# Second graph layer: twelve row gathers of a half-turn issued without waits for landings between them

## What was changed

The wait of each gather from the third on for the landing of the gather two before it is left out, with the semaphore increment that went with it (nothing waits on that semaphore). The waits ahead of the first gather of a half-turn, for its indices and for its buffer, stay, and so do the increments on landing and TensorE's waits for them.

```diff
                         e.wait_ge(s_gsum, h + 1)
                         e.sem_inc(s_gpace, 1)
                         for u in range(GP):
-                            if u > 1:
-                                e.wait_ge(s_grow[s][u % 2], i * 8 * GP + 16 * (u // 2))
-                                e.sem_inc(s_gpace, 1)
                             e.indirect_dma_start(grow[s][:, u, :], None, h1_d,
                                                  bass.IndirectOffsetOnAxis(ap=gidx[s][:, u:u + 1], axis=0))\
                              .then_inc(s_grow[s][u % 2], 16)
```

## The computation

```python
def _L1_gnn_ref(x, edge_index, W, b):
    n = x.shape[0]
    row, col = (edge_index[0], edge_index[1])
    neigh = jax.ops.segment_sum(x[row], col, num_segments=n)
    count = jax.ops.segment_sum(jnp.ones_like(col, dtype=x.dtype), col, num_segments=n)
    count = jnp.where(count == 0, jnp.asarray(1.0, x.dtype), count)
    neigh = neigh / count[:, None]
    x_aggr = jnp.concatenate([x, neigh], axis=-1)
    out = x_aggr @ W + b
    return jax.nn.relu(out)

edge_index = jnp.stack([src, dst])
h = jnp.maximum(_layernorm(x, axis=-1), 0.0)
x = x + _L1_gnn_ref(h, edge_index, L1_gnn_W, L1_gnn_b)
```

## The kernel as it stood

| | us |
|---|---|
| Median of 3 runs | 7971.08 (7969.11 to 7972.27) |
| Profiled execution, its own time | 7966.06 |
| Its span in the trace | 7964.3 |
| GpSimd busy, whole span | 5618.7 (71%) |
| VectorE busy, whole span | 5540.3 (70%) |
| TensorE busy, whole span | 4718.4 (59%) |
| ScalarE busy, whole span | 4139.3 (52%) |
| The 600 gathers of the change, busy | 576.4, first start at 2300.8, last at 3275.6 |

### One profiled run, no edit

The page is one execution under the profiler, slowest core; times in us unless marked ns, Lnnn a source line. Parts: engine busy times, 40 slices in busy tenths (PEclk is TensorE's granted clock), DMA queues, the critical chain, the costliest instruction groups (busy, mean ns, idle before and its releaser), DMA issues. The chain is left out here.

```text
span 7964.3 us, 124252 instructions
## 1 busy us (share of the span) xinstructions
PE 4718.4 (59%) x31076; PEld 3594.4 (45%) x31077; DVE 5540.3 (70%) x15828; ACT 4139.3 (52%) x10358; POOL 5618.7 (71%) x5198
## 2 busy tenths in 40 slices
PE   5988888888869999757777777777830000000001
PEld 2555544555448888646666666666720000000001
DVE  6999999999879999669999999998831111111111
ACT  4777777777647777445555555554332222222221
POOL 3888888888845655667777777773257777777776
PEclk9999999999979999756666666665555555555555
DMA  4444444444321111233333333332311111111111
GB/s 122 72 72 73 73 73 73 73 73 72 48 83 24 24 24 24 33 68 64 64 65 65 64 64 64 64 64 52 90 44 56 52 52 52 52 52 52 53 55 48
DMA packets 631345, 476.60 MB, mean 60 GB/s; under 512 B 521568, under 2 KB 537901, under 8 KB 621239
## 3 DMA queue, kind: packets, MB, share of 16 engines
q0 software_dynamic: 291520, 196.13, 17.9%
q1 hardware_dynamic: 337430, 272.89, 11.4%
q10 hardware_dynamic: 2304, 6.55, 0.2%
HBM read 293.20 MB, written 181.97 MB: 60 GB/s over the span
## 5 line engine op out<-in xcount | busy, mean ns | idle before, releaser
L966 POOL DMA_INDIRECT acc<-val,idx x1116 | 1722.8, 1544 | 396.6 <-issue 320.4
L2195 POOL DMA_INDIRECT tile_rows<-att_row_table,src_by_tile x1620 | 1530.1, 945 | 509.0 <-issue 491.7
L1237 POOL DMA_INDIRECT rows_l<-relation_table,idx x1612 | 1526.6, 947 | 508.7 <-issue 490.8
L739 PE MATMUL banks<-part 128*128 128x490 bf16 (+1 forms) x7440 | 1569.1, 366 | 218.0 <-DVE part L821 217.9
L1252 DVE TENSOR_TENSOR_SCAN sums_by_feature<-same_by_feature,banks 128x1728 f32<-128x1728 f32 x62 | 232.7, 3753 | 1788.7 <-ACT same_by_feature L1210 1788.7
L2965 PE MATMUL banks<-run,link 128*128 128x64 f32 x98 | 21.1, 421 | 2040.0 <-PEq L1198 2040.0
L2316 PE MATMUL banks<-tile_rows,prob 128*128 x4032 | 853.1, 379 | 537.6 <-DVE kept_l L2414 536.5
L739 PEld LDWEIGHTS banks<-part 128*128 128x128 bf16 x7440 | 694.4, 97 | 995.5 <-DVE part L821 280.1
L2316 PEld LDWEIGHTS banks<-tile_rows,prob 128*128 128x128 f32 x4032 | 768.0, 284 | 636.0 <-issue 636.0
L2965 PEld LDWEIGHTS banks<-run,link 128*128 128x128 f32 x98 | 21.0, 333 | 2040.7 <-issue 2040.7
L897 ACT ACTIVATE digit_distance<-iota_row,dst_digits_negated 128x128 bf16<-128x128 f32 (+1 forms) x3224 | 868.8, 357 | 2.1 <-ACT dst_digits_negated L886 0.2
(11 more groups left out here) (409 smaller groups left out, 10018.0 us busy)
## 6 DMA issues: line engine op xcount, KB each, us to landing
src_rows<-src_by_column SPq DMA_DIRECT2D x63, 1152.0 KB
piece_sums<-kept_l SPq DMA_DIRECT2D x252, 264.0 KB
running_sums<-run SPq DMA_DIRECT2D x62, 832.0 KB, 3.6
attr<-in_edge_attr SPq DMA_DIRECT2D x61, 624.0 KB, 3.7
tile_rows<-att_row_table,src_by_tile POOLq DMA_INDIRECT x1620
rows_l<-relation_table,idx POOLq DMA_INDIRECT x1612, 2.4
acc<-val,idx POOLq DMA_INDIRECT x1116, 3.1
gathered_rows<-h_table,gathered_index POOLq DMA_INDIRECT x600
```

The costliest lines, as they stand in the source:

```text
L739: last = e.matmul(ps[a][:, 0:ZW[a]], place0[(h * NZ + m) % 2][:, a, :], spread0[(h * NZ + m) % 2][n].rearrange("p b f -> p (b f)")[:, 0:ZW ...
L966: e.indirect_dma_start(acc_d[k], bass.IndirectOffsetOnAxis(ap=idx[h][:, r:r + 1], axis=0), val[h][:, r, :], None, compute_op=ALU.add).then ...
L1237: e.indirect_dma_start(gbuf[h][:, r, :], None, table, bass.IndirectOffsetOnAxis(ap=idx[h][:, r:r + 1], axis=0))\
L2195: e.indirect_dma_start(to, None, hx_d, bass.IndirectOffsetOnAxis(ap=src_col[:, t:t + 1], axis=0))\
```

## Timing with the edit

The kernel needs nearly the same time, 0.13% less.

The changed kernel takes 7961.55 us (median of 40 runs, 7954.93 to 7966.67) where the kernel before takes 7971.04 us (40 runs, 7965.27 to 7978.83). The ratio is 0.9987, with a 95% interval of 0.9983 to 0.9992: about 9.5 us less, small but clear of the noise.

The account below looks back on a forecast made before the run. The prediction took VectorE to bound the second layer's stage; GpSimd's savings counted nothing, the stretches stayed, and only the tail wait went: 7971 minus 2 us gives 7969 us, range 7958 to 7980 us.

Parts of the forecast that it names:

- VectorE bounds the stage, and GpSimd's freed time is worth nothing by itself: Second layer's stage: VectorE busy 199.65 of 200 us; the 4 us saved a half-turn are GpSimd's alone, which waits for indices instead.
- The wait at the tail goes, 2 us: After the last half-turn, TensorE's 2.08 us wait for the final rows goes, perhaps with a microsecond beside it.
- The sum of the stretches that gathers cause in VectorE's work stays, as their number does: VectorE instructions beside gathers: the number of gathers stays 600, so the summed stretches should stay, however spaced; no change in time.
- The price of one stretch, 0.20 us: VectorE instruction running beside a gather: 0.46 us where its neighbour took 0.26 us, so about 0.20 us for each gather.
- the slower side: 0.20 us doubled at each of 600 gathers costs VectorE 120 us, giving 8091 us; slower by over 0.2% had chance 0.06.
- That close succession might disturb VectorE more, the way to a slower time: Gathers in close succession disturb VectorE more than spaced ones: 120 us lost, 8091 us; slower by over 0.2% had chance 0.06.

## Afterwards

### Why the prediction came out as it did

The forecast was no change beyond 0.2%, at 7969 us with a range of 7958 to 7980 us. The time is 7961.55 us beside 7971.04 us, ratio 0.9987 (0.9983 to 0.9992). The verdict and the range held. The size did not: 2 us were forecast and 9.5 us came. That the range still held is in part luck, as nothing in the prediction bounded the term that moved.

**VectorE bounds the stage, and GpSimd's freed time is worth nothing by itself: right.** In the same 200 us in the middle of the stage VectorE is busy 199.65 us before and 198.65 us after. GpSimd's idle time moved from landings (40.6 us) to the next half-turn's indices (48.6 us).

**The wait at the tail goes, 2 us: right.** Before the change TensorE waited 2.08 us for the last rows; afterwards it does not wait, and the stretch from VectorE's last one-hot of gathered nodes to the stage's end shrank by 2.1 us.

**The sum of the stretches that gathers cause in VectorE's work stays, as their number does: wrong, and this is the step that failed.** The term was put at nothing because the number of gathers stays. The number stayed at 600, the cost of one did not. VectorE's hold-ups are read from the start of one instruction to the start of the next, against the same interval in a kernel without gathers, over 47 of the stage's 50 half-turns. The gathers held VectorE up for 44.1 us before (36.8 at their ends, 7.3 at their starts) and 34.2 us after (29.7 and 4.6). That fall of 9.9 us is the main cause of the measured gain. Drops of TensorE's clock gave 2.3 us of it back, and 0.5 us goes because VectorE catches up a few ns behind a hold-up and now does so less. So these half-turns became 7.1 us shorter; with the tail and the stage's start that makes the 9.4 us of the stage (7.14, 2.15 and 0.10 us).

The fall goes with the succession of the gathers. Before the change, the 237 gathers that GpSimd started after less than 0.4 us of idle time cost VectorE 62 ns each, and the other 326 cost 90 ns. In the changed kernel 543 of 566 start so, at 62 ns each.

What goes with the cost of one gather is where its end falls in the VectorE instruction that is running. In the kernel before, the changed one and four variants of them, an end at the usual place (230 to 239 ns after the instruction's start) held a low-digit one-hot up by 65 or 66 ns, and an end some 40 ns later, where a kernel had one, by 100 to 120 ns. For a code one-hot it is 60 to 63 and 82 to 86 ns. Before the change, with many gathers started by a landing, 46% of the ends in a one-hot fell at the late places; with gathers that follow each other every 1.25 us, 20% did. The function of place read from the kernel before gives 62.3 ns for the changed kernel's places, and 62.2 ns were measured. Two more parts of the 9.9 us are not in these means: the ends that hold VectorE up by over 20 ns became fewer (488 of 563 before, 438 of 566 after), and the hold-ups at starts fell by 2.7 us. Of the 7.1 us at the ends, about half is fewer hold-ups and about half cheaper ones.

This timeline of VectorE in the kernel before shows a late one:

```profile
2810.56 0.24 DVE L1416 TENSOR_SCALAR hot_src_lo<-columns_bf,codes 128x128 bf16<-128x128 bf16 x1
2810.73 0.49 DVE L1417 TENSOR_SCALAR hot_code<-columns_bf,codes 128x196 bf16<-128x196 bf16 x1
2810.91 0.34 DVE L1416 TENSOR_SCALAR hot_src_lo<-columns_bf,codes 128x128 bf16<-128x128 bf16 x1
2811.17 0.25 DVE L1417 TENSOR_SCALAR hot_code<-columns_bf,codes 128x196 bf16<-128x196 bf16 x1
```

```profile
2810.24 0.94 POOL L1363 DMA_INDIRECT gathered_rows<-h_table,gathered_index  x1 [1.06 <-DMA gathered_rows<-h_table,gathered_index]
```

The gather runs from 2810.24 to 2811.18 us. The low-digit one-hot that starts at 2810.91 is followed by the next instruction 0.26 us later, at the gather's end, where 0.16 us is the rule.

**The price of one stretch, 0.20 us: too large, by more than double.** It was read from the busy times of two neighbours, 0.46 and 0.26 us. Busy times of overlapping instructions do not add: above, the instruction of 0.49 us delays nothing, as its successor starts 0.18 us after it, on time. From start to start one gather cost 78 ns before the change (44.1 us over 564 gathers in those half-turns) and 60 ns after it (34.2 over 566). At 78 ns for each of the 600, the slower side would have been priced at some 47 us rather than 120.

**That close succession might disturb VectorE more, the way to a slower time: the opposite happened,** and not because waits are harmful. With gathers held up by waits on VectorE's own progress the kernel took 7957.89 us beside 7969.66 us, and the hold-ups were 34.8 us. With the landing waits kept but moved to the gather four before, which had long landed, it took 7962.49 us beside 7975.36 us, with 33.5 us. With gathers held up by ScalarE's copies, 34% of the ends in a one-hot were late, and the hold-ups were 37.8 us. Leaving all gathers out gave 7921.28 us beside 7969.66 us, and no hold-ups: the 48 us are what the gathers cost before the change, most of it as hold-ups (44.4 us of it lie in the stage).

**Not foreseen: drops of TensorE's clock.** The changed kernel has three short drops of the granted clock, to 0.5 (1.2 GHz) for 3.4 us each, in the 47 half-turns where the kernel before has one, and they cost VectorE 3.3 us against 0.9. When the first gather of each half-turn of the changed kernel was started later, there were nine, at 8.4 us, and the kernel took 7964.08 us beside 7969.66 us: half of the stage's gain was lost again (996.0 us against 991.4 us, and 1000.8 us before the change) at unchanged hold-ups (34.3 us). Each of the 17 drops in the traces of the two kernels and their variants came shortly after TensorE had waited 1.6 to 1.8 us in a row for a one-hot. But such a wait alone does not decide: the changed kernel has 22 of over 1.55 us in these half-turns and three drops, and the kernel before has 16 and one.

The Trainium skill, page "SBUF — State Buffer", section "Who interferes with whom", says that `tensor_scalar` in a 2-port mode and GpSimd take the same port pair and that the one that comes second is fully blocked. The direction agrees with the traces here: without gathers the hold-ups are gone. But the trace does not show VectorE blocked for the 940 ns of a gather's instruction, as that page of the Trainium skill has it for "the whole instruction"; it shows 60 to 100 ns for most, at its end, and for some starts about 45 ns more, and the measurement decides.

What stays open: why landing-started gathers end at the late places so often and hold VectorE up at their starts more often, since delaying the first gather by ScalarE's copies changed the places but not the sum; and why the number of clock drops differs between kernels. The number was counted in one trace of each kernel. The hold-up is shown to need the gathers and to go with the place, but the place is not shown to be its cause. At the late places the next VectorE instruction starts within some 15 ns of the gather's end, so a later end and a longer hold-up are in part the same thing. Nor is the place independent of VectorE: in the changed kernel a gather starts 1249 ns after the last one where their ends fall in a low-digit and then in a code one-hot (mean of 180), and 1262 ns after it the other way round (mean of 155), which is about the time of seven one-hots and one hold-up in either case. That the hold-up is the port is the Trainium skill's account, not a result of these runs.

### What to carry to other kernels

An engine with time to spare is not free: each of its DMA issues can hold up the bounding engine, so count them, and price one from start to start of the bounding engine's instructions, never from their busy times. A wait on a slack engine can matter by moving its work against the bounding engine's sequence. Here that was worth 0.1%, while leaving the gathers out, work and all, was worth 0.6%, which bounds what any rearrangement of their times could bring.

### What the runs showed of the hardware

- An indirect DMA issued by GpSimd (128 rows of 256 bytes, 940 ns of its instruction) held up a running bf16 one-hot of VectorE as it ended, mostly by 60 to 100 ns (at most 128 ns, and by less than 10 ns for one gather in five in the changed kernel). At the usual places the hold-up was the same within a few ns in six kernels. At its start it cost some 45 ns more for 30% of the gathers in the kernel before, and for 8% where the first gather came later.
- After a wait of TensorE of 1.79 us the granted clock stood at 0.5 (1.2 GHz) for 3.4 us, in a stage that otherwise runs at 1.0. Such a drop cost VectorE 0.6 to 1.2 us in the kernels here, by way of the codes that ScalarE hands it late.
